# Vision-transformer tower: small TensorE steps in halves with block-diagonal fp32 weights, embedding two images ahead

### What does this kernel compute?

```python
emb = einsum('bnk,ek->bne', patches, W) + b;  h = emb + pos_embed
x = layernorm(h);  q, k, v = x @ Wq + bq, x @ Wk + bk, x @ Wv + bv      # 8 heads, hd = 8
scores = einsum('bihd,bjhd->bhij', q, k) / sqrt(hd) + col_bias          # bias from the edges
h = h + (softmax(scores) @ v) @ Wo + bo
y = layernorm(h);  probs = softmax(y @ router_w.T);  top 2, renormalised
h = h + y + sum_e combine[:, e] * (gelu(y @ w1[e] + b1[e]) @ w2[e] + b2[e])
```

### What does the change do?

The slots hold other steps, one each, and six steps are split into two halves in two slots. The weights of the embedding, v and output projection become block-diagonal (or laid twice), so that one matmul covers two chunks of tokens; the input of the embedding is laid out to match. The normalised tokens stay fp32 and are turned by one fp32 transpose, without the split into bf16 parts; q and k come from fp32 matmuls of 64 rows. Embedding and normalisation run two images ahead, the rest of the preparation one. The bias of the output projection is added by GpSimd. VectorE's work is placed by slot of its own. The router's exponential moves from block 52 to 38.

```diff
-AUX_SLOTS = {2: ["embed"], 7: ["norm_t0"], 8: ["norm_t1"], 9: ["qk0"], 10: ["qk1"], 11: ["v"], 14: ["sq"],
-             18: ["out_proj"], 19: ["flag"], 23: ["post_t"], 25: ["router"], 31: ["combine_t"]}
-PREP = ["embed", "norm_t0", "norm_t1", "qk0", "qk1", "v", "sq", "flag"]
+AUX_SLOTS = {0: ("qk0", 0), 1: ("qk0", 1), 2: ("qk1", 0), 4: ("qk1", 1), 6: ("out_proj", 0), 7: ("out_proj", 1),
+             10: ("sq", 0), 13: ("post_t", 0), 16: ("router", 0), 18: ("router", 1), 19: ("flag", 0), 20: ("v", 0),
+             21: ("v", 1), 23: ("embed", 0), 24: ("embed", 1), 26: ("combine_t", 0), 29: ("norm_t", 0)}
+HALVED = ["qk0", "qk1", "out_proj", "router", "v", "embed"]
+LEAD = ["embed", "norm_t"]
+PREP = ["qk0", "qk1", "v", "sq", "flag"]
 POST = ["out_proj", "post_t", "router", "combine_t"]
-ROUTER_EXP_BLOCK = 52
+FIRST_STEPS = [("embed", 0), ("norm_t", 0), ("qk0", 0), ("qk1", 0), ("v", 0), ("embed", 1), ("norm_t", 1), ("sq", 0),
+               ("flag", 0)]
+CENTRE_SLOT, SCALE_SLOT, LEAD_SLOT, NORM_SLOT = 7, 9, 25, 27
...
+            def add_bo(b):
+                g.wait_ge(xn_made, b + 1)
+                rows = H_all[:, ds(b * NCH, NCH), :]
+                g.tensor_tensor(rows, rows, b_o[:, :].unsqueeze(1).broadcast_to([P, NCH, D]),
+                                ALU.add).then_inc(bo_added, 1)
...
-            def split_tokens(src, rest, parts, link, ready, before):
-
-                link(v.tensor_copy(parts[:, :, 0, :], src[:, :, :]))
-                link(v.tensor_tensor(rest[:, :, :], src[:, :, :], parts[:, :, 0, :], ALU.subtract))
-                v.tensor_copy(parts[:, :, 1, :], rest[:, :, :]).then_inc(ready, 1)
-                v.tensor_copy(parts[:, :, 3, :], parts[:, :, 0, :])
...
+            def lead_rows(n, c):
+                return H_all[:, ds(n * NCH, NCH) if c is None else ds(n * NCH + c, 1), :]
+
+            def lead_centre(n, st):
+                link, close = st["lead"]
+                centre(lambda c: lead_rows(n, c), stats, mv, ve, centred, link, var_ready)
+                close()
+
+            def lead_step(step, n, filled, st):
+
+                v.wait_ge(aux_filled, filled)
+                if step == "embed":
+                    st["lead"] = chain(lead_chain, LEAD_CHAIN * n, LEAD_CHAIN)
+                    v.tensor_tensor(by_half(H_all[:, ds(n * NCH, NCH), :]), by_chunk(aux), by_half(posb[:, :, :]),
+                                    ALU.add).then_inc(aux_drained, 1)
+                    v.wait_ge(aux_drained, filled)
+                    alone(v)
+                    measure(lambda c: lead_rows(n, c), stats, st["lead"][0])
+                else:
+                    v.tensor_copy(xnT[:, :], aux).then_inc(aux_drained, 1)
+
+            def normalise(n):
+
+                scales = rstd[:, :].rearrange("p (t c) -> p t c", t=2).unsqueeze(3).broadcast_to([P, 2, NCH // 2, D])
+                v.wait_ge(rstd_ready, n + 1)
+                v.tensor_tensor(xn[:, :, :, :].rearrange("p c t d -> p t c d"), by_half(centred[:, :, :]), scales,
+                                ALU.mult).then_inc(xn_made, 1)
...
-                if step == "embed":
+                if step == "qk0":
                     st["link"], st["close"] = chain(prep_chain, PREP_CHAIN * bp, PREP_CHAIN)
                 link, close = st["link"], st["close"]
                 v.wait_ge(aux_filled, filled)
-                if step == "embed":
-                    v.tensor_tensor(H_all[:, ds(bp * NCH, NCH), :], aux.rearrange("p (c e) -> p c e", e=D),
-                                    posb[:, :, :], ALU.add).then_inc(aux_drained, 1)
-                    v.wait_ge(aux_drained, filled)
-                    alone(v)
...
-                elif step in ("norm_t0", "norm_t1"):
-                    n = int(step[-1])
-                    v.tensor_copy(xn_stacks[:, n, :], aux.bitcast(BF16)).then_inc(aux_drained, 1)
-                elif step in ("qk0", "qk1"):
+                if step in ("qk0", "qk1"):
                     n = int(step[-1])
                     v.tensor_scalar(qk[:, n * BANK:(n + 1) * BANK], aux, b_qk[:, 0:1], scale_qk[:, 0:1],
                                     ALU.add, ALU.mult).then_inc(aux_drained, 1)
-                elif step == "v":
+                if step == "v":
                     if later(bp):
                         v.wait_ge(va_ready, 2 * bp)
-                    v.tensor_tensor(v_new[:, :, :], aux.rearrange("p (c e) -> p c e", e=D),
-                                    b_v[:, :].unsqueeze(1).broadcast_to([P, NCH, D]),
+                    v.tensor_tensor(by_half(v_new[:, :, :]), by_chunk(aux),
+                                    b_v[:, :].unsqueeze(1).unsqueeze(1).broadcast_to([P, 2, NCH // 2, D]),
                                     ALU.add).then_inc(aux_drained, 1)
+                elif step == "qk1":
...
-            def aux_step(step, n, done, drained):
-
-                pe.wait_ge(aux_drained, drained) if not (isinstance(drained, int) and drained == 0) else None
+            def aux_step(step, n, drained, part=None):
+
+                halves = (0, 1) if part is None else (part,)
+                chunks = [c for c in range(NCH // 2) if c // 2 in halves]
+                if drained and 0 in halves:
+                    pe.wait_ge(aux_drained, drained)
                 if step == "embed":
                     pe.wait_ge(x_loaded, 16 * (n + 1))
-                    for c in range(NCH):
-                        last = pe.matmul(aux[:, c * D:(c + 1) * D], xT[:, c * P:(c + 1) * P], w_tok[:, :],
+                    for c in chunks:
+                        last = pe.matmul(aux[:, c * P:(c + 1) * P], xT[:, c * P:(c + 1) * P],
+                                         w_tok[:, :, :].rearrange("k t e -> k (t e)"), start=True, stop=True)
+                elif step == "norm_t":
+                    pe.wait_ge(xn_made, n + 1)
+                    alone(pe)
+                    for c in range(NCH // 2):
+                        last = pe.transpose(aux[:, c * P:(c + 1) * P],
+                                            xn[:, c, :, :].rearrange("p t d -> p (t d)"), ident[:, :])
+                elif step in ("qk0", "qk1"):
+                    rows = slice(D * int(step[-1]), D * int(step[-1]) + D)
+                    for i in halves:
+                        cols = slice(i * BANK // 2, (i + 1) * BANK // 2)
+                        last = pe.matmul(aux[:, cols], w_qk[rows, :, :].rearrange("k a e -> k (a e)"), xnT[rows, cols],
                                          start=True, stop=True)
-                elif step in ("norm_t0", "norm_t1"):
-                    stack = int(step[-1])
-                    pe.wait_ge(xn_ready, 2 * n + stack + 1)
-                    alone(pe)
-                    for c in range(NCH):
-                        last = pe.transpose(aux.bitcast(BF16)[:, c * P:(c + 1) * P],
-                                            xn_parts[:, c, 2 * stack:2 * stack + 2, :].rearrange("p a d -> p (a d)"),
-                                            ident_bf[:, :])
+                elif step == "v":
+                    for c in chunks:
+                        last = pe.matmul(aux[:, c * P:(c + 1) * P], xnT[:, c * P:(c + 1) * P],
+                                         w_v[:, :, :].rearrange("k t e -> k (t e)"), start=True, stop=True)
 ...
-                elif step in ("qk0", "qk1"):
-                    i = int(step[-1])
-                    for turn, stack in TURNS:
-                        last = pe.matmul(aux, w_parts[:, turn, QK_COLS], xn_stacks[:, stack, i * BANK:(i + 1) * BANK],
-                                         start=(turn == 0), stop=(turn == 2))
-                elif step == "v":
-                    for c in range(NCH):
-                        for turn, stack in TURNS:
-                            last = pe.matmul(aux[:, c * D:(c + 1) * D], xn_stacks[:, stack, c * P:(c + 1) * P],
-                                             w_parts[:, turn, V_COLS], start=(turn == 0), stop=(turn == 2))
...
-                    for c in range(NCH):
-                        last = pe.matmul(aux[:, c * D:(c + 1) * D], ON[:, c * P:(c + 1) * P], w_o[:, :],
-                                         start=True, stop=True)
+                    for c in chunks:
+                        last = pe.matmul(aux[:, c * P:(c + 1) * P], ON[:, c * P:(c + 1) * P],
+                                         w_o[:, :, :].rearrange("k t e -> k (t e)"), start=True, stop=True)
...
-                last.then_inc(aux_filled, 1)
+                if 1 in halves or step not in HALVED:
+                    last.then_inc(aux_filled, 1)
...
-                    last = v.tensor_tensor(oT_norm[:, ih, :, HD * hg:HD * hg + HD], oT[:, :, 0:HD],
+                    col = 2 * HD * ih + HD * hg
+                    last = v.tensor_tensor(oT_norm[:, :, col:col + HD], oT[:, :, 0:HD],
                                            o_inv[:, :].unsqueeze(2).broadcast_to([P, BANK // 32, HD]), ALU.mult)
-                    if hg:
```

(198 more changed lines are left out.)

135 lines of the change are left out of this document (54 added, 81 removed).

### What does the profiler show before the change?

How to read it: one execution, slowest core, us unless ns; L and a number is a source line. 1 busy time by engine, 2 the same in 40 slices (tenths; PEclk the granted TensorE clock), 3 DMA queues, 4 the chain that set the end, 5 groups by cost and what they waited for, 6 DMA issues and landing times. The chain is left out here.

```text
span 1234.4 us, 23590 instructions
## 1 busy us (share of the span) xinstructions
PE 1131.4 (92%) x8738; PEld 343.7 (28%) x8738; DVE 733.6 (59%) x1956; ACT 1034.6 (84%) x1124; POOL 118.6 (10%) x128
## 2 busy tenths in 40 slices
PE   2269999999999999999999999999999999899998
PEld 2022222222222222222222222222222222243332
DVE  8634365656565656565656575757575641567654
ACT  0059999999999999999999999999999999945553
POOL 4303010101010101010100000000010100000000
PEclk9999999999999999999999999999999999999999
DMA  1133131323131313131323122222222130022231
GB/s 39 53 79 82 37 82 47 81 49 81 49 80 50 80 50 79 50 80 50 79 51 79 50 74 56 66 59 67 61 68 60 54 84 10 14 64 69 65 85 48
DMA packets 61672, 75.96 MB, mean 62 GB/s; under 512 B 25988, under 2 KB 31108, under 8 KB 61532
## 3 DMA queue, kind: packets, MB, share of 16 engines
q1 hardware_dynamic: 59452, 73.78, 23.6%
q10 hardware_dynamic: 1600, 0.27, 0.1%
q0 software_dynamic: 480, 0.06, 0.1%
HBM read 37.47 MB, written 36.49 MB: 60 GB/s over the span
## 5 line engine op out<-in xcount | busy, mean ns | idle before, releaser
L1134 ACT ACTIVATE probs<-psum 128x1024 f32<-128x1024 f32 x1024 | 951.2, 1105 | 46.1 <-PE psum L1327 45.4
L1343 PE MATMUL psum<-probs,VA 128*32 128x512 f32 x4096 | 545.6, 605 | 8.2 <-DVE oT L1202 7.4
L1327 PE MATMUL psum<-QA,KA 54*128 54x512 bf16 x2048 | 349.6, 386 | 34.1 <-ACTq L1153 10.4
L1327 PEld LDWEIGHTS psum<-QA,KA 54*128 54x128 bf16 x2048 | 81.5, 93 | 536.0 <-ACT probs L1134 493.4
L1343 PEld LDWEIGHTS psum<-probs,VA 128*32 128x32 f32 x4096 | 82.6, 108 | 139.0 <-issue 104.9
L1202 DVE STREAM_TRANSPOSE oT<-psum 128x512 f32<-128x512 f32 x64 | 45.8, 715 | 122.9 <-PE psum L1343 122.4
L1169 ACT ACTIVATE probs<-psum,b 128x1024 f32<-128x1024 f32 x64 | 67.8, 1110 | 54.2 <-PE psum L1396 54.2
L1274 DVE TENSOR_TENSOR probs<-probs,psum 128x1024 f32<-128x1024 f32 x64 | 78.1, 1221 | 51.4 <-PE psum L1406 31.6
L1134 ACT ACT_TABLE_LOAD x1 | 1.3, 1283 | 72.5 <-issue 72.5
L1396 PE MATMUL psum<-m_x,w 64*128 64x512 f32 x256 | 60.5, 591 | 1.5 <-ACT probs L1169 1.5
L1420 PE MATMUL psum<-probs,w 128*64 128x512 f32 x256 | 60.9, 598 | 0.0
(11 more groups left out here) (185 smaller groups left out, 934.6 us busy)
## 6 DMA issues: line engine op xcount, KB each, us to landing
QA<-q_parts_d SPq DMA_DIRECT2D x64, 192.0 KB
KA<-k_parts_d SPq DMA_DIRECT2D x64, 192.0 KB
q_parts_d<-qk_parts SPq DMA_DIRECT2D x32, 192.0 KB, 2.5
k_parts_d<-qk_parts SPq DMA_DIRECT2D x32, 192.0 KB, 2.7
xT<-in_xT SPq DMA_DIRECT2D x16, 256.0 KB, 3.4
q_parts_d<-qk_parts SPq DMA_DIRECT2D x32, 128.0 KB, 2.7
k_parts_d<-qk_parts SPq DMA_DIRECT2D x32, 128.0 KB, 2.6
x_d<-x2T SPq DMA_DIRECT2D x16, 256.0 KB, 2.0
```

Of the source, the lines that this page charges most:

```text
L1134: nc.scalar.activation(probs[:, k % PROB_BUFS, :], score_buf(buf_of(k)), ACT.Exp).then_inc(exped, 1)
L1327: last = pe.matmul(score_buf(buf_of(k))[:, (g % 2) * BANK:(g % 2 + 1) * BANK], KA[rows_of(h, SCORE_ROWS), h // 2, jt * P:(jt + 1) * P], QA ...
L1343: last = pe.matmul(o_acc[32 * g:32 * g + 32, :], VA[:, jt, h, :], probs[:, k % PROB_BUFS, (g % 2) * BANK:(g % 2 + 1) * BANK], start=(jt == ...
```

### How fast was the old version?

| | us |
|---|---|
| time, median of 3 runs | 1233.62 |
| time of the profiled execution | 1236.53 |
| its span | 1234.4 |
| PE busy | 1131.4 (92%) |
| ScalarE (ACT) busy | 1034.6 (84%) |
| VectorE (DVE) busy | 733.6 (59%) |
| GpSimd (POOL) busy | 118.6 (10%) |
| granted TensorE clock | 1.0 |

### What did the forecast say?

The prediction took ScalarE's exponentials to set attention's pace, with PE's long steps causing their idle time. 1233.6 - 35 (idle time) - 1 (tail) + 1 (start) = 1198.6 us; it predicted 1199 us, range 1190 to 1213.

### What happened to the run time?

The edit saved 3.4% of the run time.

| | before | after |
|---|---|---|
| time, median | 1233.7 us (4 runs) | 1191.32 us (4 runs, 1190.73 to 1191.73) |
| ratio | | 0.9656, interval 0.964 to 0.9673 |
| profiled execution / its span | 1236.53 / 1234.4 us | 1191.13 / 1189.1 us |
| ScalarE starts the exponentials | 73.8 us | 72.8 us |
| ScalarE ends them | 1071.8 us | 1027.4 us |

A forecast was written before the change was run, and what follows sets the result against it.

The forecast's parts named there:

- 0.98 us at the image's turn: Attention: ScalarE's idle time where PE puts a long small step between two quads, placed at the image's turn, 0.98 us.
- ScalarE sets the pace and waits for PE where a long step stands: Attention: exponentials busy 951.2 us; 45.4 of 46.1 us idle ahead of them end with a score matmul.
- A half adds 0.55 us to a quad, which the buffers carry: Attention: a quad with a half takes about 2.1 us, 0.23 us over ScalarE's pace; three score buffers should carry dense slots.
- Of 45.4 us idle, 41 can go and 6 stay, so 35 us: ScalarE's idle time: about 4 us belong to the start; 6 left for dense slots, flags and image turns; 35 us saved.
- VectorE is off this path: Attention: VectorE loses the token split and one transpose, but this was said to be off the path; no time given.
- The start gets 0 to 3 us longer: Start: weight and token splits swapped for a second embedding and normalisation on VectorE, 0 to 3 us more.
- The tail gets 1 us shorter: Tail: its output projection is shorter by 1 us.

### Why was the prediction right, and which steps missed?

The cause of the 42.4 us is that ScalarE, which sets the pace of attention, is kept supplied. Before, PE stayed with the embedding for 1.89 us and with the output projection for 2.00 us at a time, longer than the three score buffers last, and had five small steps in five neighbouring quads. ScalarE stood still 2.83 us per image at five places and lost 0.11 us of overlap at each. After, three stops of 0.24, 0.12 and 0.04 us are left, and an image takes 59.56 us instead of 62.42; over about 15 images that is 43 us.

The runs split the gain. Starting from the changed kernel with both measures undone (steps whole, two steps as eight matmuls of 64 columns: 1225.9 us), which is 7.8 us under the kernel before:

- Fewer, wider matmuls for embedding and output projection (2.0 us to 1.16 us each) gave 26.1 us with whole steps (to 1199.8 us) and 25.0 us with halves (1216.3 to 1191.3 us). In the old kernel, with its old slots and old VectorE order, the same alone, with half of the token chunks left out of the two steps, gave 26.4 us (1206.6 us). This is the main cause.
- Splitting six steps gave 8.5 us once they were short, 9.6 us while two of them were long. Splitting two long ones in the old kernel gave 14.4 us (1218.9 us).
- The other 7.8 us lie in what no run isolated: slots, token preparation without parts, two images ahead, VectorE's order. In the old kernel with the two steps shortened, the stops that remain are those of 0.31, 0.35 and 0.40 us at turned tokens, q, k and v; that the wider spacing removes them is read from the trace, not tried alone.

Point by point:

- The stop of "0.98 us at the image's turn": misread. It stands behind the output projection, which held PE for 2.00 us, and at the image's turn there is no stop. With the output projection and the embedding split in the old kernel it shrank to 0.33 us, and with the two shortened to 0.14 us. The sum took nearly all idle time as gone, this stop included, so the misreading did not change it.
- "ScalarE sets the pace and waits for PE where a long step stands": right, as the runs that changed only these steps show. With the six steps whole, at 1.02 to 1.16 us each, an image had six stops of 0.05 to 0.16 us and took 60.19 us against 59.56; a visit of 2.00 us cost a stop of 0.98 us.
- "A half adds 0.55 us to a quad, which the buffers carry": 0.65 us, and they did, but for the three short stops per image, 0.24 us the longest.
- "Of 45.4 us idle, 41 can go and 6 stay, so 35 us": the mis-sized term. 37.9 us of idle time went, and 4.9 us of busy time besides, because each stop also costs the 0.107 us by which neighbouring exponentials overlap. The attention stage got 43.4 us shorter. This is why the time fell 8 us below the 1199 us forecast, near the lower bound of 1190.
- "VectorE is off this path": wrong as it was put. It holds only for the order that the change gives it. With the scaling, the normalisation and the weighing put back right behind their steps, in the new slots, the kernel took 1311.1 us, 119.8 us more: PE waited 80.4 us for the evacuations against 0.9 us, and TensorE's granted clock fell to half behind such waits (0.963 on average over the run, against 1.0). Which of the three moves costs most wasn't tried. The prediction says nothing of where VectorE's waits for GpSimd (1.6 us each) stand ahead of an evacuation.
- "The start gets 0 to 3 us longer": borne out as far as can be told. The two profiles say 1.0 us shorter (first exponential at 72.8 instead of 73.8 us), but that execution of the kernel before took 2.8 us more than its median and VectorE waited 5.03 us at v in its start; with two steps split and the same start the wait was 1.55 us and the first exponential came at 70.05 us, 2.8 us before the changed kernel's. The times give 43.4 + 0.9 - 42.4 = 1.9 us longer. Both figures are estimates.
- "The tail gets 1 us shorter": 0.9 us.

### What carries over to other kernels?

Where one engine is fed through a few buffers, look at how long the feeding engine stays away at one time and how close such visits stand, not at its busy sum: cut the length of the longest visit first, by fewer and wider matmuls, and split it second. Price a stop as its idle time plus the overlap that back-to-back instructions lose, and look for stops too short for the view. When slots are moved, see for each queue what stands between a wait on a slow engine and the drain that everybody needs; the order of an engine with 43% idle time was worth 120 us here.

### What did the runs show of the hardware?

- For fp32 matmuls with a 128 x 128 stationary operand, 64 moving columns took nearly as long as 128: four of the first took 1.10 us (eight records, two for each), four of the second 1.16 us. The width was almost free.
- An exponential of 128 x 1024 from PSUM takes 1.02 us behind a stop, and each further one in the row adds 0.917 us. In an unbroken row the recorded lengths grow all the same: with the steps whole, from 1.017 us for the second to 1.267 us for the 22nd, with starts 0.904 us apart. So the mean length rose from 1105 to 1145 ns with this change while the busy time fell; the length on record is not the price.
- TensorE's granted clock fell to its lower level, 1.2 GHz, where PE had stood still for 2.3 to 3.6 us in the middle of attention (VectorE's order put back). Not every such wait had a fall next to it. In the changed kernel, whose PE waited 0.47 us at most once the first few exponentials were done, it stayed at 1.0.
